# Loads, folds and gate work of the setup phase put in another order in a one-core mixture-of-experts, attention and LSTM kernel

**Trace summary.** How to read it: one execution, slowest core, us unless ns; L and a number is a source line. 1 busy time by engine, 2 the same in 40 slices (tenths; PEclk the granted TensorE clock), 3 DMA queues, 4 the chain that set the end, 5 groups by cost and what they waited for, 6 DMA issues and landing times.

```text
span 1615.5 us, 46420 instructions
## 1 busy us (share of the span) xinstructions
PE 1314.2 (81%) x17890; PEld 965.6 (60%) x17890; DVE 1033.7 (64%) x3178; ACT 918.0 (57%) x2132; POOL 9.2 (1%) x18
## 2 busy tenths in 40 slices
PE   4786988898888888897889888897989898766457
PEld 3553667666566656675666656575767666544334
DVE  6784657676666666675766657665767676654554
ACT  5664566666566656665565656666666666333211
POOL 2000000000000000000000000000000000000000
PEclk9997999999999999999999999999999999765655
DMA  7953312222212111222222121112222120010024
GB/s 248 332 222 130 105 67 68 74 67 74 69 61 73 59 36 57 80 61 75 67 70 70 61 60 69 41 55 75 67 74 67 67 67 15 14 54 15 9 81 134
DMA packets 113741, 128.71 MB, mean 80 GB/s; under 512 B 74829, under 2 KB 98008, under 8 KB 109402
## 3 DMA queue, kind: packets, MB, share of 16 engines
q1 hardware_dynamic: 112858, 125.38, 24.2%
q10 hardware_dynamic: 640, 0.10, 0.0%
HBM read 102.91 MB, written 22.57 MB: 78 GB/s over the span
## 4 chain that ended last, share of the span: by engine, by line
PE 47%; DVE 22%; issue 10%; ACT 10%; DVEq 1%; ACTq 0%; SPq 0%; DMA 0%
PE bank L727 8%; PE bank L743 7%; PE bank L939 5%; PE bank L951 5%; PE bank L956 4%; PE bank L884 4%; DVE mneg L1478 3%; PE bank L789 3%; DVE hh L1407 2%; PE bank L834 2%; DVE pre L1542 2%; DVE pre L1544 2%; ACT probs L1123 2%; DVE prod L1548 2%; PE bank L915 2%
## 5 line engine op out<-in xcount | busy, mean ns | idle before, releaser
L727 PE MATMUL bank<-xs,wsel 128*128 128x256 f16 x1536 | 206.8, 276 | 23.8 <-ACT hh L1073 23.8
L1158 ACT ACTIVATE gates<-pre 128x128 f32<-128x128 f32 x256 | 80.7, 315 | 252.8 <-DVE pre L1544 251.3
L743 PE MATMUL bank<-hh,wsel 128*128 128x256 f16 x1536 | 216.2, 287 | 5.7 <-DVE hh L1407 5.7
L951 PE MATMUL bank<-hs,lstm_w 128*128 128x16 f16 x4096 | 142.9, 170 | 69.5 <-DVE hs L1555 50.7
L951 PEld LDWEIGHTS bank<-hs,lstm_w 128*128 128x128 f16 x4096 | 132.5, 97 | 101.3 <-DVE hs L1555 67.6
L1542 DVE TENSOR_TENSOR pre<-bank,xw 128x128 f32<-128x128 f32 x256 | 74.2, 290 | 182.6 <-PE bank L956 179.5
L1478 DVE TENSOR_REDUCE mneg<-bank 128x2 f32<-128x512 f32 x256 | 168.6, 686 | 34.5 <-PE bank L849 34.3
L1123 ACT ACTIVATE probs<-bank 128x512 f32<-128x512 f32 x256 | 140.7, 594 | 85.5 <-PE bank L884 67.5
L727 PEld LDWEIGHTS bank<-xs,wsel 128*128 128x128 f16 x1536 | 136.7, 98 | 61.2 <-ACT hh L1073 29.0
L1407 DVE TENSOR_TENSOR hh<-sq,hh 128x512 f16<-128x512 f32 x192 | 131.7, 688 | 63.9 <-ACT hh L1073 63.8
L743 PEld LDWEIGHTS bank<-hh,wsel 128*128 128x128 f16 x1536 | 142.9, 102 | 49.3 <-issue 25.2
(11 more groups left out here) (215 smaller groups left out, 2050.8 us busy)
## 6 DMA issues: line engine op xcount, KB each, us to landing
wsel<-expert_blocks SPq DMA_DIRECT2D x30, 2053.0 KB, 8.7
xt<-in_xT SPq DMA_DIRECT2D x16, 256.0 KB, 2.7
xw<-in_ew SPq DMA_DIRECT2D x4, 1024.0 KB, 9.6
hist<-in_ew SPq DMA_DIRECT2D x4, 1024.0 KB, 9.8
expert_blocks<-wsel SPq DMA_DIRECT2D x8, 512.0 KB, 11.5
xr<-in_xL SPq DMA_DIRECT2D x16, 256.0 KB, 3.3
mixed<-an SPq DMA_DIRECT2D x16, 256.0 KB, 2.1
an<-mixed SPq DMA_DIRECT2D x256, 16.0 KB, 1.9
```

Of the source, the lines that this page charges most:

```text
L727: ins = mm(bank[:, second * T:(second + 1) * T], w1[wp][:, c, ch * P:(ch + 1) * P], xs[:, xp, c, :], start=(second == 0 and k == 0 and c = ...
L743: ins = mm(y_bank[:, m * T:(m + 1) * T], w2[wp][:, ch, m * P:(m + 1) * P], hh[:, hp, ch, :], start=(ch == 0 and k == 0 and m == 0), stop=( ...
L951: mm(hb[:, g, 0:B], wl[1][1][:, cc, g * P:(g + 1) * P], last[:, 0, cc, prev, :], start=(g == 0 and cc == 0), stop=False, skip_group_check= ...
L1158: A(gates[:, 0:GC], pre[:], ACT.Tanh, scale=UN / 2).then_inc(s_sig, 1)
```

**Old kernel.**

| what | before |
|---|---|
| time, median of 3 | 1617.14 us (1608.62 to 1624.74) |
| the profiled execution's own time | 1617.32 us |
| its span | 1615.5 us |
| TensorE matmuls busy | 1314.2 us, 81% |
| VectorE busy | 1033.7 us, 64% |
| ScalarE busy | 918.0 us, 57% |
| mean granted TensorE clock | 0.916 |
| chain that ended last, by engine | TensorE 47%, VectorE 22%, issue 10%, ScalarE 10% |

**Reference program.**

```python
# mixture of experts: 4 experts, 2 chosen for each sequence, and a shared one
gate_in = concat([x.mean(tokens), head_and_proprio.mean(), wrist_and_proprio.mean()])
logits  = (gate_in @ gate_w + gate_b) * (1 + scale) + shift      # scale, shift from silu(cond) @ time_w
scores  = softmax(logits); w, idx = top_k(scores, 2); w = w / (w.sum() + 1e-8)
m = sum_e w_e * mask_e * (gelu(x @ ew1[e] + eb1[e]) @ ew2[e] + eb2[e]) + shared(x)
x = x + attention(m, qkv_w, qkv_b, proj_w, proj_b)               # 16 heads of 16, rotary
h = lstm(x, h0=cond)                                             # over the axis of 16 sequences, 256 rows
e = argmin_e loss_e(mean(h), mean(h * h))                        # one of 8 adapters for each sequence
y = relu(h @ down_W[e] + down_b[e]) @ up_W[e] + up_b[e]
x = x + (h @ base_W.T + base_b) + (y @ conv_W[e].T + conv_b[e])
```

**Modification.**

- The sync engine issues the load of the down weights (`DOWN`) and two of the three loads of up and conv weights ahead of `expert_load(2, 0)`; the third comes behind it.
- Fold 0 moves from h45 of iteration 1 to h0 of iteration 2, and the others are spaced anew; all eight are in iteration 2.
- In the second routing, `choose` moves from h40 and h41 to h38 and h40, `gate_table` from h42 to h41, the matmul that spreads the table (`RT`) from h43 to h45, and `gate_copies` from h44 to h46.
- In the first routing, the table, its matmul and the copies leave the setup code ahead of iteration 0 and go into it at h18, h22 and h23.
- The load of the condition has its own semaphore, which ScalarE waits on ahead of the sigmoid's exp; the load of `ident` moves from ScalarE's queue to the sync engine's.
- In VectorE's start code the small operations on the condition stand ahead of the token sums, and `logits(0)` ahead of `cut(1)`.

```diff
         early_consts = [
-            (condt, d["condT"]), (gw[:], d["gw"]), (tw[:], d["tw"]), (grow[:], d["grow"].partition_broadcast(16)),
-            (rev[:], d["rev"].partition_broadcast(16)), (ident[:], d["ident"]),
+            (gw[:], d["gw"]), (tw[:], d["tw"]), (grow[:], d["grow"].partition_broadcast(16)),
+            (rev[:], d["rev"].partition_broadcast(16)),
         ]
...
-        for e, (h, it) in enumerate(((45, 1), (0, 2), (2, 2), (4, 2), (6, 2), (9, 2), (12, 2), (15, 2))):
+        for e, (h, it) in enumerate(((0, 2), (2, 2), (4, 2), (6, 2), (8, 2), (11, 2), (13, 2), (15, 2))):
             PE_AT.setdefault(h, []).append(("FD", e, it))
             DVE_AT.setdefault(h + 1, []).append(("FO", e, it))
...
-        DVE_AT.setdefault(40, []).append(("CH", 0, 1))
-        DVE_AT.setdefault(41, []).append(("CH", 1, 1))
-        DVE_AT.setdefault(42, []).append(("GT", 1, 1))
-        PE_AT[43].append(("RT", 1, 1))
-        DVE_AT[44].append(("GC", 1, 1))
+        DVE_AT.setdefault(38, []).append(("CH", 0, 1))
+        DVE_AT.setdefault(40, []).append(("CH", 1, 1))
+        DVE_AT.setdefault(41, []).append(("GT", 1, 1))
+        PE_AT[45].append(("RT", 1, 1))
+        DVE_AT.setdefault(46, []).append(("GC", 1, 1))
+        DVE_AT[18].append(("GT", 0, 0))
+        PE_AT[22].append(("RT", 0, 0))
+        DVE_AT.setdefault(23, []).append(("GC", 0, 0))
...
             load_chunk(2)
+            sp.dma_start(ident[:], d["ident"]).then_inc(s_early, 16)
...
             load_next(BASE)
-            expert_load(2, 0)
             load_next(DOWN)
             for i in range(FOLD0, NCH):
+                if i == NCH - 1:
+                    expert_load(2, 0)
                 free(i - len(SLOTS))
...
             for h in range(2 * HC):
                 moe(h, 0)
-                if h == HC - 1:
-                    spread(0)
...
+            act.dma_start(condt, d["condT"]).then_inc(s_silu, 16)
             for dst, src in early_consts:
                 act.dma_start(dst, src).then_inc(s_cond, 16)
-            act.wait_ge(s_cond, 16 * len(early_consts))
+            act.wait_ge(s_silu, 16)
             A(small[:, 256:288], small[:, 0:32], ACT.Exp, scale=-1.0).then_inc(s_ga, 1)
...
                     link(V.memset(sums[:], 0.0))
-                    sum_x(SUMS[0])
                     dve.wait_ge(s_ga, 1)
...
+                    sum_x(SUMS[0])
...
             gate_inputs(0)
+            logits(0)
             cut(1)
-            logits(0)
             choose(0, 0)
             choose(1, 0)
             first_two()
             other_two()
             cut(2)
-            gate_table(0)
             for g in range(GROUPS):
                 if g == GROUPS - 1:
                     cut(EXPERTS[0])
                 moe(("HL", 0, g), 0)
-                if g == 1:
-                    gate_copies(0)
```

More of the change, by code:

```diff
@@ L247, in mixer_kernel @@
         s_cond = sem("s_cond")
+        s_silu = sem("s_silu")
         s_cn = sem("s_cn")
@@ L1211, in _ @@
             cast(2)
-            act.wait_ge(s_early, 16)
+            act.wait_ge(s_early, 32)
             for g in range(GROUPS):
@@ L1275, in constants @@
                 if n == 0:
-                    dve.wait_ge(s_cond, 16 * len(early_consts))
+                    dve.wait_ge(s_early, 32)
                     dve.wait_ge(s_const, 16 * len(consts))
@@ L1321, in logits @@
                 lg, md, mx = route[:, 0:4], route[:, 4:12], route[:, 12:13]
+                if n == 0:
+                    dve.wait_ge(s_cond, 16 * len(early_consts))
                 dve.wait_ge(s_gp, 2 * n + 1)
@@ L1377, in gate_table @@
                     link(V.tensor_scalar(row[:, 6 + n:7 + n], pos[n], -1.0, float(E), ALU.mult, ALU.add))
+                if r == 0:
+                    dve.wait_ge(s_early, 32)
                 for n in range(8):
@@ L1601, in do @@
                     elif x[0] == "GT":
-                        gate_table(1)
+                        gate_table(x[1])
                     elif x[0] == "GC":
-                        gate_copies(1)
+                        gate_copies(x[1])
                     elif x[0] in ("HL", "AC", "CA", "CX"):
```

**Effect.** Faster: a run takes 0.94% less time than it did.

| what | before | after |
|---|---|---|
| time, median of 10 | 1617.70 us | 1600.74 us (1595.92 to 1607.57) |
| ratio of the times, 95% interval | | 0.9906 (0.9887 to 0.9924) |
| span of the profiled execution | 1615.5 us | 1597.1 us |
| mean granted TensorE clock in it | 0.916 | 0.925 |
| TensorE matmuls busy | 1314.2 us, 81% | 1307.0 us, 82% |

The change is faster: 15.2 us by the ratio (1617.7 x 0.0094), between 12.3 and 18.3 us. The two profiled spans lie 18.4 us apart, which is one execution of each.

What follows compares the result with a forecast made beforehand. TensorE was taken as the bound over most of the span, with the diff acting in the first 200 us; 11.1 (hole) + 2 (clock) + 2 (second routing) + 1 (start) = 16 us gave 1601 us, range 1593 to 1610 us.

Steps and rivals of the forecast that it cites:

- The chance of over 1%: Whole kernel: faster by over 1% 0.50, within 1% 0.47, slower by over 1% 0.03.
- The whole hole of 11.1 us: Iteration 1, TensorE behind ScalarE's wait for the down weights: issued soon after 103 us, they save the whole 11.1 us.
- TensorE's clock behind the hole: First matmuls after the hole, 1.46 us for six against 0.83 us; some three such groups give about 2 us back.
- the second routing: Iteration 1, 3.15 us hole before the gate table's matmul: moving it two half groups later hides it; counted 2 us.
- The first `choose` ahead of the row maxima: VectorE in the second routing: first `choose` stands ahead of work feeding the scores, so only 2 us counted of 3.15 us.
- the start: Up to 60 us: exp skips the last small load's wait, first expert load about 1 us earlier; 1 us in all.
- The folds: Folds, all eight now in iteration 2: they only move, counted as 0.
- no later work hides the gain: Pipeline after iteration 1: its loop starts later by exactly what iteration 1 loses, so the 16 us sum stays.
- The feared way to the other side: Nearly full VectorE and delayed expert load take back everything and more, near 1620 us; slower by over 1% 0.03.

Runs made afterwards that it cites:

- the start parts alone: Kernel before with the condition's own semaphore, ident on the other queue, VectorE's start order and first gate table inside iteration 0; 1613.07 us, ratio 0.9982.

**Why the prediction was right, and which of its terms were off.**

The main cause of the gain is one load. The sync engine works its list in order, and the down weights stood behind a load of expert weights that waited until expert 0 of batch 1 was done. So they were issued at 118.44 us, when ScalarE had been ready for them since 117.49 us, and landed 8.9 us later behind the 2 MB of the expert; ScalarE idled 9.92 us and TensorE 11.14 us. With that one line moved and nothing else, they landed 3.4 us after their issue at 105.00 us, TensorE's hole was 1.10 us, and the kernel took 1606.23 us against 1617.43 us, 11.3 us less by the ratio (5.0 to 17.6 us). With only the order put back in the changed kernel the hole was 11.46 us and 5.8 of the 15.2 us were left.

The Trainium skill, page "PSUM — Partial Sum Buffer", section "Engine vs sequencer instructions", says that the queue of ScalarE is strictly first in, first out. The trace agrees: the gelus that TensorE needed waited with the cast for its 9.92 us.

The prediction, point by point:

- The total: 1601 us within 1593 to 1610 us was forecast, 1600.74 us measured. The 16 us of the sum stand against 15.2 us (12.3 to 18.3). The chance of over 1% was put at 0.50; the measured 0.94% lies just under it, and the interval of the ratio holds 1%.
- The whole hole of 11.1 us was counted: 10.0 us came, as a wait of 1.12 us stays. Ahead of the next gelu ScalarE still has the cast of the down weights itself, 1.04 us, and a table load of 1.28 us; the term left both out.
- About 2 us were counted for TensorE's clock behind the hole, from three groups of matmuls at 1.46 us for six instead of 0.83 us. This term failed. In the kernel after, the second six matmuls behind the wait, at 119.23 us, still take 1.46 us. From the first matmul behind the wait to the second layer's first (131.89 to 137.24 us before, 117.71 to 122.74 us after) it takes 5.03 us instead of 5.35 us, so 0.3 us, and with the order put back and a hole of 11.46 us ahead of it the same stretch also took 5.03 us. I had read the lower clock as the price of the long hole, but it comes behind the short waits that remain there too. It isn't the same each time: with the second routing put back, the first six matmuls behind a wait of 1.11 us ran in 0.83 us. Even then the stretch took 4.42 us, 0.9 us less than before, because TensorE waited for row maxima from VectorE in between; so 2 us weren't there to be had.
- For the second routing 2 us were counted: the right mechanism, and too small. The stretch of TensorE that holds it, from the second layer of batch 1's last expert to batch 2's first chosen expert, fell from 48.22 to 45.07 us, by 3.15 us. The wait of 3.15 us ahead of the table's matmul went, and with it the slow matmuls behind (2.74 us for 12 before; the same 12 took 1.48 us after). The first `choose` ahead of the row maxima brought a wait of 1.18 us, as feared, and it is inside the 3.15 us. In the time the routing's share isn't told apart: 11.3 us (7.4 to 15.0) were left with it put back, against 15.2 us.
- For the start 1 us was counted: the first expert load did go out 1.27 us earlier, but the first chosen expert started 3.06 us earlier (31.61 against 34.67 us). The prediction took the loads as the only limit. Before, VectorE built the gate table (22.3 to 26.2 us) ahead of the low parts that ScalarE's next gelus waited for, and ScalarE in turn held the cast of the first expert weights to 28.43 us; after, that cast ran at 24.59 us. This is read from the traces; the table's move wasn't run by itself. In the time the start parts gave 2.9 us alone, not told apart from zero (0.9957 to 1.0007).
- The folds only move and were counted as 0: nothing else was seen. With the folds all in iteration 2 and the second routing put back, the stage from the load of batch 3 to that of batch 4 took 84.77 us, against 84.40 us before.
- That no later work hides the gain: the span behind the load of batch 4 took 1384.5 us before and 1384.3 us after. That is one execution each, of a stage that went from 1377.5 to 1384.5 us over all kernels run; but the time also fell by 11.3 us for a hole that had shrunk by 10.0 us.
- The feared way to the other side, a full VectorE and a late expert load that take everything back, didn't come. VectorE had room, since it had stood idle with the others in the hole (8.04 us of idle time ahead of its own part of the down weights). The expert load wasn't held up either: it was issued at 113.84 us, 4.15 us earlier than before (117.99 us), as all of that stage was, and landed in 8.1 us against 8.0 us.

So the routing's term was too small by about 1.2 us and that of the start by about 2 us (this one not told apart from the scatter), and those of the hole and the clock were too large by 1.1 and 1.7 us. As measured they make 10.0 + 0.3 + 3.2 + 2.9 = 16.4 us. The hole, most of the sum, was read rightly; that the total came within 1 us is luck, because the errors nearly cancel.

**What to carry to other kernels.**

When an engine idles for a load, look at when the load was issued and what stood ahead of it in the list of its issuing engine: here the data was needed at 117.49 us, the load could go out at 105.00 us once its line was moved, and another load's wait had held it to 118.44 us. One line moved gave 11.3 us of the 15.2 us of a change with a dozen edits.

Cutting the traces at an event that all kernels share shows such a thing to within 0.5 us where the whole time scatters by over 10 us. Such a cut follows the engine that releases it: the loads of x are released by VectorE, so the cost of the table's wait appeared one stage late, and two rows on TensorE itself placed it. Small work in a serial chain costs most where it stands ahead of an operand that another engine needs next, as the table did here, with 3.15 us of waiting on TensorE.

**What the runs showed of the hardware.**

The clock after a short wait is not the same in each execution. At 44.8 us, behind a wait of about 2.1 us, 24 matmuls took 2.79 us in the kernel after and 4.46 us in the one with the start parts alone, both with the same code up to there: the granted clock from 40 to 50 us was 1.00 in the first and 0.83 in the second, so part of the stretch ran at 1.2 instead of 2.4 GHz. This gives 1.7 us of the 3.2 us by which their first stages differ (94.98 and 98.17 us), and it happens again behind a wait of 2.4 us, with 1.47 and 2.74 us for six matmuls: at 84.56 and 87.75 us, where both are at the same transposes, the whole 3.2 us is there. The Trainium skill, page "TensorE: Matmul & The Clock Gate", section "Part 1: The HAM clock gate", says that the clock has these two levels alone and that idle time brings the lower one; the trace agrees, with 1.46 us for six matmuls behind the hole of 11.14 us and 0.83 us ahead of it.
